# Routing in the logits' PSUM bank, states summed from PSUM and masked on ScalarE, values stored a second time by head, new instruction orders

## The edit

Four things are changed. (1) The logits are no longer copied to SBUF by ScalarE: VectorE reads them in PSUM, keeps their differences, ranks and the selected weights in the rest of the same bank, and takes over the differences from GpSimd. (2) The state is summed over chunks straight from PSUM without a mask, and ScalarE masks the sum in four activations. (3) ScalarE writes the values a second time in the order of the heads, for the state product. (4) Banks, starts, loops and drains of all engines have a new order; the experts' part runs up to two samples later.

```diff
-BANKS = {0: [("WO", -2), ("T1", 3), ("TQ0", 1)], 1: [("F2", -7), ("TQ1", 1)], 2: [("QK0", 1), ("V", 1)],
-         3: [("T5", -7), ("SC0", 0), ("KV1", 1)], 4: [("SC1", 0), ("O0", 0)], 5: [("SC2", 0), ("O1", 0)],
-         6: [("T4", -5), ("SC3", 0), ("KV0", 1)], 7: [("QK1", 1), ("F1", -5), ("SS", -1)]}
+BANKS = {0: [("WO", -2), ("KV0", 1), ("QK1", 2)], 1: [("TQ0", 1), ("F2", -8)],
+         2: [("T4", -7), ("TQ1", 1), ("T1", 3)], 3: [("SC0", 0), ("SS", -1), ("QK0", 2)],
+         4: [("SC1", 0), ("T5", -8), ("KV1", 1)], 5: [("SC2", 0), ("F1", -7)],
+         6: [("SC3", 0), ("O0", 0)], 7: [("V", 1), ("O1", 0)]}
 # FREED
-"V": v_done, "KV0"/"KV1": kvm_done, "F1": lg_done
+"V": vk_done, "KV0"/"KV1": state2_done, "F1": z_done
 # TensorE, state product
-rhs = v[b % 2][C * f:C * f + C, t].rearrange("p (m d n r x) -> p n r x m d", m=2, n=NH, r=2, x=2)
-last = mm(kv_ps[f][C * x:C * x + C, at:at + C], lhsT, rhs[:, n, x])
+first = (2 * n + x) * C
+last = mm(kv_ps[f][C * x:C * x + C, at:at + C], lhsT, vk[b % 2][C * f:C * f + C, t, first:first + C])
 # TensorE, loop
 for i in range(2, 13):
-    project(i + 1, 0); t5(i - 7); t4(i - 5); out_proj(i - 2); project(i + 1, 1); scores(i); base(i - 7)
-    t1(i + 3); f1(i - 5); lora_b(i - 7); values(i + 1); t2(i + 1); inter(i); kv(i + 1)
-    sum_squares(i - 1); pv(i, 0); pv(i, 1)
+    scores(i); values(i + 1); t4(i - 7); out_proj(i - 2); lora_b(i - 9); t5(i - 8); f1(i - 7)
+    t2(i + 1); inter(i); kv(i + 1); sum_squares(i - 1); pv(i, 0); pv(i, 1)
+    project(i + 2, 0); base(i - 8); project(i + 2, 1); t1(i + 3)
 # ScalarE
+def values_by_head(b):
+    for t, rows in enumerate((P, C)):
+        last = act.activation(vk[b % 2][0:rows, t].rearrange("p (s m d) -> p m d s", m=2, d=D),
+                              bank("V")[0:rows, t * E:(t + 1) * E].rearrange("p (m d s) -> p m d s", m=2, d=D), ACT.Copy)
+    last.then_inc(S["vk_done"], 1)
+def same_head(b):
+    act.wait_ge(S["state2_done"], NH * (b + 1))
+    for j in range(4):
+        last = act.activation(state[b % 2][:, :, :, D * j:D * j + D], raw[b % 2][:, :, :, D * j:D * j + D],
+                              ACT.Copy, scale=mine[:, j:j + 1])
+    last.then_inc(S["state_done"], 1)
-def f1_evac(b): act.activation(f1s[b % 2][:], bank("F1")..., ACT.Copy)
 # GpSimd
-def logit_differences(b): pool.tensor_tensor(ldiff[:], lg (along j), lg (along i), ALU.subtract)
 # VectorE, take_state
-dve.tensor_tensor(s[:, 0], even[:, 0], same, ALU.mult)
-dve.tensor_tensor(kvm[:, 1], odd, same, ALU.mult)
-dve.tensor_tensor(kvm[:, 2], even[:, 1], same, ALU.mult)
+for n in range(NH): dve.tensor_copy(s[:, 0, n], even[:, 0, n])
 # then as before s[:, c, n] = s[:, c - 1, n] * cdecay + (kvm before, PSUM now)
 # VectorE, routing: same operations, in PSUM (ldiff_ps, rank_ps, sel_ps) instead of SBUF, and
+dve.tensor_copy(lg[b % 2][:], lg_ps)
+dve.tensor_tensor(ldiff_ps, lg_ps (along j), lg (along i), ALU.subtract)
-dve.scalar_tensor_tensor(out=wsel[p][:], in0=rank[p][:], scalar=2.0, in1=lexp[p][:], op0=ALU.is_lt, op1=ALU.mult)
+dve.scalar_tensor_tensor(out=sel_ps, in0=rank_ps, scalar=2.0, in1=lexp[b % 2][:], op0=ALU.is_lt, op1=ALU.mult)
 # z = f1s * wexp before, f1_ps * wexp now
...
```

More of the change, by code:

```diff
@@ L141, in build @@
         kd = two("kd", [P, NT, H, D])
-        v = two("v", [P, NT, E])
+        v, vk = two("v", [P, NT, E]), two("vk", [P, NT, E])
         vx = two("vx", [P, NT, 2, 2, P])
@@ L146, in build @@
         qdT = two("qdT", [P, NT, NH, 2, C])
-        kvm = sb("kvm", [P, 3, NH, C])
+        raw = two("raw", [P, 3, NH, C])
         state = two("state", [P, 3, NH, C])
@@ L154, in build @@
         gstep, gsign, gmag, gates16 = (t[0:NB].rearrange("p t c -> p (t c)") for t in up2 + up)
-        f1s = two("f1s", [P, NT, NA + NE])
-        lg = [t[:, :, NA:NA + NE] for t in f1s]
+        lg = two("lg", [P, NT, NE])
         lmax = two("lmax", [P, NT])
         lsub, lexp = two("lsub", [P, NT, NE]), two("lexp", [P, NT, NE])
-        ldiff, ahead = sb("ldiff", [P, NT, NE, NE]), sb("ahead", [P, NT, NE, NE])
-        rank, wsel, wexp = (two(n, [P, NT, NE]) for n in ("rank", "wsel", "wexp"))
+        ahead = sb("ahead", [P, NT, NE, NE])
+        wexp = two("wexp", [P, NT, NE])
         wsum, wrec = two("wsum", [P, NT]), two("wrec", [P, NT])
@@ L184, in build @@
         kv_ps = [bank(f"KV{f}") for f in range(2)]
+        f1_ps = bank("F1")[:, 0:NT * (NA + NE)].rearrange("p (t c) -> p t c", t=NT)
+        lg_ps = f1_ps[:, :, NA:NA + NE]
+        routing = bank("F1")[:, NT * (NA + NE):]
+        ldiff_ps = routing[:, 0:NT * NE * NE].rearrange("p (t i j) -> p t i j", t=NT, i=NE)
+        rank_ps, sel_ps = (routing[:, NT * NE * (NE + k):NT * NE * (NE + k + 1)].rearrange("p (t e) -> p t e", t=NT)
+                           for k in range(2))
         def mod_ps(which):
@@ L279, in store_gates @@
                 sp.wait_ge(S["gates_stored"], 16)
+            spread_values(0)
+            load(8)
             store_gates()
             attention_gate(0)
-            spread_values(0)
-            load(8)
             spread_values(1)
             load(9)
+            spread_values(2)
+            load(10)
+            attention_gate(1)
             for i in range(2, 13):
[L289 to L295, removed]
+                store(i - 11)
+                experts_gate(i - 8)
+                attention_gate(i)
+                spread_values(i + 1)
+                load(i + 9)
+            store(2)
+            store(3)
+            store(4)
+            experts_gate(5)
+            experts_gate(6)
+            spread_values(14)
+            store(5)
+            attention_gate(13)
             experts_gate(7)
-            store(5)
+            spread_values(15)
+            attention_gate(14)
             store(6)
-            spread_values(14)
-            attention_gate(12)
+            experts_gate(8)
+            attention_gate(15)
+            experts_gate(9)
             store(7)
[L302 to L306, removed]
             experts_gate(10)
             store(8)
-            attention_gate(15)
+            experts_gate(11)
             store(9)
-            experts_gate(11)
+            experts_gate(12)
             store(10)
-            experts_gate(12)
+            experts_gate(13)
             store(11)
-            experts_gate(13)
             store(12)
             experts_gate(14)
+            experts_gate(15)
             store(13)
-            experts_gate(15)
             store(14)
@@ L609, in _ @@
             pv(1, 1)
+            project(3, 0)
+            project(3, 1)
+            t1(4)
             for i in range(2, 13):
-                project(i + 1, 0)
-                t5(i - 7)
-                t4(i - 5)
+                scores(i)
+                values(i + 1)
+                t4(i - 7)
                 out_proj(i - 2)
[L616 to L622, removed]
+                lora_b(i - 9)
+                t5(i - 8)
+                f1(i - 7)
                 t2(i + 1)
@@ L628, in _ @@
                 pv(i, 1)
-            project(14, 0)
-            t5(6)
-            out_proj(11)
[L633 to L638, removed]
+                project(i + 2, 0)
+                base(i - 8)
+                project(i + 2, 1)
+                t1(i + 3)
+            lora_b(4)
+            scores(13)
+            values(14)
+            t4(6)
+            out_proj(11)
+            t5(5)
+            f1(6)
             t2(14)
-            f1(8)
-            project(15, 0)
+            inter(13)
             kv(14)
-            inter(13)
             sum_squares(12)
@@ L646, in _ @@
             pv(13, 1)
+            project(15, 0)
             project(15, 1)
+            base(5)
+            t4(7)
+            lora_b(5)
+            scores(14)
+            t2(15)
+            values(15)
+            out_proj(12)
+            t5(6)
+            f1(7)
+            inter(14)
+            kv(15)
+            pv(14, 0)
+            pv(14, 1)
+            sum_squares(13)
+            t4(8)
+            base(6)
+            scores(15)
+            t4(9)
+            lora_b(6)
+            out_proj(13)
+            f1(8)
             t5(7)
             base(7)
-            t4(9)
+            inter(15)
             lora_b(7)
-            out_proj(12)
-            scores(14)
-            values(15)
+            t4(10)
             f1(9)
[L656 to L671, removed]
             sum_squares(14)
@@ L674, in _ @@
             pv(15, 1)
-            t4(12)
+            t5(8)
+            out_proj(14)
+            sum_squares(15)
+            f1(10)
+            base(8)
+            t4(11)
+            lora_b(8)
+            t5(9)
+            out_proj(15)
             f1(11)
-            t5(9)
             base(9)
             t5(10)
-            sum_squares(15)
             lora_b(9)
+            t4(12)
+            base(10)
+            f1(12)
+            lora_b(10)
             t4(13)
[L683 to L686, removed]
             t5(11)
+            base(11)
```

(364 more changed lines are left out.)

388 lines of the change are left out of this document (130 added, 258 removed), and 4 rows, old and new, of the table FREED.

## The program it belongs to

```python
mod = (silu(c) @ wmod).reshape(16, 6, 1, 256)          # sa, ca, ga, sb, cb, gb
ga, gb = sign(ga)*max(|ga|, 0.25), sign(gb)*max(|gb|, 0.25)
h = layernorm(x) * (1 + ca) + sa
q, k, v = rotary(h @ Wq), rotary(h @ Wk), h @ Wv       # 16 heads of 16
for each chunk of the sequence:                        # linear attention with decay per head
    out = (q * q_decay) @ state + ((q @ k.T) * dmask) @ v
    state = r_C * state + (k * k_decay).T @ v
x = x + ga * (rms_norm(out) * rms_w) @ Wo
h = layernorm(x) * (1 + cb) + sb
logits = h @ router_w.T                                # 8 experts, the two largest are kept
w = the two largest of softmax(logits), divided by their sum, 0 elsewhere
x = x + gb * (h @ weight.T + 2 * ((h @ lora_A.T) * w) @ lora_B)
```

## Where the time went without the edit

| what | before |
| --- | --- |
| median of 3 runs | 286.87 us |
| profiled execution, its own time | 287.81 us |
| its span, first to last instruction | 285.9 us |
| TensorE busy | 256.4 us (90%) |
| VectorE busy | 228.7 us (80%) |
| GpSimd busy | 186.1 us (65%) |
| ScalarE busy | 169.6 us (59%) |
| mean granted TensorE clock | 0.984 |

### One profiled run, no edit

The page is one execution under the profiler, slowest core; times in us unless marked ns, Lnnn a source line. Parts: engine busy times, 40 slices in busy tenths (PEclk is TensorE's granted clock), DMA queues, the critical chain, the costliest instruction groups (busy, mean ns, idle before and its releaser), DMA issues.

```text
span 285.9 us, 11372 instructions
## 1 busy us (share of the span) xinstructions
PE 256.4 (90%) x4392; PEld 227.8 (80%) x4392; DVE 228.7 (80%) x659; ACT 169.6 (59%) x402; POOL 186.1 (65%) x251
## 2 busy tenths in 40 slices
PE   1599999999999999898989989898999989798562
PEld 1469888889889889888888878887997989798452
DVE  2739987888877999788897879687788989979870
ACT  2647657558686877584756657574652776656310
POOL 2539753748768778587594949486673867776451
PEclk9999999999999999999999999999999999989987
DMA  7970322131231212120201212130221240221312
GB/s 214 361 268 13 93 73 70 40 85 40 57 95 28 89 40 76 39 78 22 67 31 39 76 40 76 39 77 21 77 64 32 57 96 3 76 55 57 106 59 75
DMA packets 26244, 21.45 MB, mean 75 GB/s; under 512 B 3648, under 2 KB 25280, under 8 KB 26192
## 3 DMA queue, kind: packets, MB, share of 16 engines
q1 hardware_dynamic: 24752, 20.51, 25.1%
q10 hardware_dynamic: 1440, 0.22, 0.5%
HBM read 12.31 MB, written 4.23 MB: 58 GB/s over the span
## 4 chain that ended last, share of the span: by engine, by line
PE 74%; issue 10%; DVE 7%; POOL 4%; ACT 2%; ACTq 2%; DMA 1%; POOLq 1%; DVEq 0%
PE ps L327 47%; PE ps L330 16%; PE ps L425 5%; PE ps L383 3%; PE ps L537 2%; DVE pT L1357 2%; ACTq L716 2%; POOL X L1109 1%; POOL h2Tlo L1080 1%; PE ps L503 1%; DVE z L1440 1%; DVE wsel L1422 1%; ACT xn L744 1%; DVE up L1390 1%; POOL rstd L1028 1%
## 5 line engine op out<-in xcount | busy, mean ns | idle before, releaser
L327 PE MATMUL ps<-wqkv_hi,hThi 128*128 128x512 f32 (+1 forms) x128 | 46.4, 362 | 0.0
L327 PE MATMUL ps<-wqkv_lo,hThi 128*128 128x512 f32 (+1 forms) x128 | 43.7, 341 | 0.0
L327 PE MATMUL ps<-wqkv_hi,hTlo 128*128 128x512 f32 (+1 forms) x128 | 43.4, 339 | 0.0
L1357 DVE TENSOR_TENSOR pT<-ps,dmask 128x1024 f32<-128x1024 f32 x32 | 37.7, 1217 | 3.3 <-PE ps L327 3.1
L1046 POOL TENSOR_TENSOR qk<-rotc,rots 128x256 f32<-128x256 f32 x32 | 24.5, 765 | 20.8 <-DVE rots L1307 20.8
L1095 POOL TENSOR_TENSOR rrms<-ms,half 128x2 f32<-128x2 f32 x16 | 11.6, 726 | 34.0 <-DVE ms L1377 34.0
L1028 POOL TENSOR_TENSOR rstd<-ve,half 128x2 f32<-128x2 f32 x32 | 22.3, 698 | 9.5 <-ACT neg L727 9.5
L1109 POOL TENSOR_TENSOR X<-X,up 128x512 f32<-128x512 f32 x16 | 20.6, 1290 | 9.5 <-DVE up L1463 9.4
L327 PEld LDWEIGHTS ps<-wqkv_hi,hTlo 128*128 128x128 f32 x128 | 24.3, 190 | 3.0
L327 PEld LDWEIGHTS ps<-wqkv_hi,hThi 128*128 128x128 f32 x128 | 24.4, 190 | 2.9 <-issue 0.4
L756 ACT ACTIVATE hT<-ps,modT 128x256 f32<-128x256 f32 x32 | 16.3, 561 | 16.4 <-PE ps L383 16.4
(11 more groups left out here) (111 smaller groups left out, 812.5 us busy)
## 6 DMA issues: line engine op xcount, KB each, us to landing
X<-in_x SPq DMA_DIRECT2D x16, 256.0 KB, 4.3
vx<-v SPq DMA_DIRECT2D x64, 64.0 KB, 2.5
out<-X SPq DMA_DIRECT2D x16, 256.0 KB, 2.2
gate_a<-gates_dram SPq DMA_DIRECT2D x16, 128.0 KB, 3.5
gate_b<-gates_dram SPq DMA_DIRECT2D x16, 128.0 KB, 3.6
wmod<-in_wmod SPq DMA_DIRECT2D x1, 1024.0 KB, 11.0
wqkv<-in_wqkv SPq DMA_DIRECT2D x1, 768.0 KB, 7.2
wmod<-in_wmod SPq DMA_DIRECT2D x1, 512.0 KB, 4.2
```

What stands on the lines that cost most here:

```text
L327: return pe.matmul(out, lhsT, rhs, start=start, stop=stop)
L1357: dve.tensor_tensor(pT[t][:].rearrange("p f r n x q -> p (f r) (n x q)"), scores_ps[:, :, t * NH * 2 * C:(t + 1) * NH * 2 * C], dmask[:], ...
```

## Measured

The kernel now needs 6.4% less time.

The changed kernel takes 269.45 us (267.51 to 271.34, four runs) where the kernel before took 287.06 us in the same comparison: a ratio of 0.936, 95% interval 0.924 to 0.948, so 6.4% faster.

A forecast was written before the change was run, and what follows sets the result against it. TensorE was taken to bound the kernel: 256.4 us of work plus about 29.5 us of holes. Gains of 5 + 3 + 1.5 + 1 - 1.5 = 9 us gave 278 us, range 269 to 286 us.

The forecast's parts named there:

- The state product: TensorE's state product: contiguous reads of values by head instead of a stride of eight save 0.2 us per sample, 3 us in all.
- 1.5 us gained on VectorE: VectorE's selection of two experts with operands in PSUM, and dropped masks: 1.5 us, as VectorE is near the limit in the drain.
- 1.5 us lost: Drain: experts' part up to two samples later leaves more there, and F1 stays taken until weighed z is written; 1.5 us charged.
- counter-case: Drain: first expert products wait for the previous sample's whole routing; it grows 12 us, ending at 290 us; slower: chance 0.13.
- The holes before the transposes: Loop, before transposes of q and k: projecting and rotating an iteration earlier removes six 0.79 us TensorE waits, 5.0 us.
- ScalarE hides its new work: ScalarE takes over about 1.4 us of new work per sample, expected to hide.
- The start gives 1 us: Start of the kernel: the reordered start gives about 1 us.

## Looking back

### Why the prediction was too small

The forecast was 278 us, a gain of 9 us; 17.6 us came. The direction was right, the reason of one term was wrong, and two terms were far too small.

**The state product was mis-sized.** The prediction compared it with the inter-chunk product and took 0.2 us per sample, 3 us in all, for making its reads contiguous. It is 0.48 us per sample: the piece of the chain with the state product and part of the sum of squares went from 1.18 to 0.70 us, and the instructions' busy time from 18.1 to 10.5 us, 7.6 us. With the strided reads put back into the changed kernel, it took 274.66 us (0.953 of before instead of 0.936), about 5 us more. The prediction had worked out 0.33 us from its rows and then shaded it; even that was too small, as it rested on 0.51 + 0.34 us for the contiguous piece, which took 0.70. The Trainium skill, page "SBUF — State Buffer", section "Door 1: The DMA port swizzle", gives a reason: full rate needs at least two accesses to one 16-byte line, so four float32 elements are as far as a free stride goes. The stride here is eight elements; 293 against 219 ns per instruction agrees with it.

**The waits for the weighed first product z were netted to nothing.** For the drain the prediction set 1.5 us gained on VectorE against 1.5 us lost, as more of the experts' part is left there. Its counter-case had the drain grow by 12 us, since each first expert product must wait for the routing of the sample before (12 us are two samples at its 6 us, where it names one more). Waits for z were in fact the larger term, but they went away instead of growing. In the kernel before, TensorE waited 7.1 us in the drain for z or its low part. With the new orders, but strided reads, VectorE's masks and routing in SBUF, it was 4.0 us, and in the changed kernel 0.3 us; no first expert product waits there. From the last attention product to the end the three kernels take 43.0, 42.1 and 38.1 us. With only routing's intermediates put back into SBUF it is 42.0 us, so it is routing in PSUM that shortens the drain, by about 4 us in the traces. Part of the 43.0 us is the clock: in the kernel before the granted clock was 0.50 from 249.5 to 252.5 us and from 277 to 280 us, with TensorE busy throughout; by an estimate from these stretches half of their 6 us is lost.

**The holes before the transposes: size right, reason wrong.** The prediction hoped for 5 us from them, since "the rotated q and k are projected only in the same iteration". They had been written 5 us earlier; the transposes waited for a PSUM bank. They took over the bank of the experts' sum, which VectorE frees when it multiplies that sum by its gate, and this gating stood behind routing. In the kernel before, moving that one step ahead of the routing removed the holes and took 283.67 us (ratio 0.983), with projections and rotations where they were. So the term came out at its size for another reason, which is luck.

Routing was late because VectorE's selection of two experts, 16 elements per partition, took 1.4 to 2.1 us in the first eight samples, each time ending 0.03 to 0.05 us after an instruction of GpSimd on 128x128 to 128x512 elements. The Trainium skill, page "SBUF — State Buffer", section "Terms", says that VectorE and GpSimd arbitrate for a shared pair of ports by an exclusive lock, and that the loser blocks fully. The trace agrees for these: the same selection took 0.20 us when it started behind them, and with ranks and result in PSUM it took 0.17 to 0.18 us in all 16 samples, although in 12 of them it lies wholly inside a GpSimd instruction on 128x512 elements. GpSimd's powers on 128x2 elements (0.7 us) did not hold up even the selection from SBUF (0.17 to 0.22 us). With routing in SBUF under the new order the wait in the loop moved to the comparison ahead of the selection (742 ns against 288), where TensorE did not wait for it.

**ScalarE hides its new work: right in the new order only.** ScalarE's busy time rose from 169.6 to 194.1 us, and taking its masks away again left the time where it was (ratio 0.936). But the second copy of the values put into the kernel before gave nothing (289.25 us, ratio 1.000): TensorE saved 6.5 us of work and idled 8.1 us more, 3.8 of them in waits for that copy.

**The start gives 1 us: wrong.** TensorE's idle time in the first 30 us went from 9.9 to 9.8 us, and in the next 30 from 0.2 to 2.2 us.

The main cause, then: TensorE sets the pace, and the change took 8.3 us of work from it, nearly all of it the strided reads of the state product (7.6 us by their rows; 6.3 us came back when they were put back), and 8.0 us of idle time on balance: the six waits for a bank (5.0 us) and 6.3 us of waits for z went, while a hole of 2.05 us and some waits at the start came. The new orders, with the logits read in PSUM, are worth 3.0% (279.62 us; moving one step in the old order gives 1.7% by itself), and the contiguous reads, for which ScalarE's copy found room in that order, 1.7% more. Another 1.7% lies in routing and masks together: the traces put about 4 us of it on routing in PSUM, in the drain, and the times leave the split open.

### What to carry to other kernels

Compare the mean time of matmuls with the same shape: where one group is a third slower, look at its access pattern, and price it by the full difference. A wait that the profile calls "issue" is read from the timeline: list what the waiting step takes, a PSUM bank included, and see which release ends just before it. A saving on the bottleneck engine counts only if the engine that pays for it has room in the order; try the two together. Small VectorE instructions beside long GpSimd ones are worth a look at their single durations: with ranks and result in PSUM the selection here went from up to 2.1 us to 0.18.

### What the runs showed of the hardware

The profiled execution of the changed kernel, of 271.34 us, has a hole of 2.05 us in the middle of an attention product, where the profile shows no wait, and then a slower clock. Windows of the kernel after (clock is the column behind the fifth engine):

```profile
170.00:172.00 2.00, 1.76 (x98) 1.55 (x91) 1.51 (x11) 2.00 (x5) 0.43 (x1) 1.00 0.64 154
172.00:174.00 2.00, 0.19 (x11) 0.19 (x12) 1.28 (x6) 0.64 (x3) 0.89 (x2) 1.00 0.50 155
174.00:176.00 2.00, 2.00 (x19) 1.60 (x15) 0.00 (x0) 1.08 (x2) 0.00 (x0) 0.63 0.22 48
176.00:178.00 2.00, 2.00 (x10) 1.80 (x9) 1.08 (x4) 0.23 (x1) 0.18 (x1) 0.51 0.04 8
```

TensorE stood still for 2.05 us while the other engines worked; behind that the granted clock was 0.63 and 0.51 (0.5 is 1.2 of 2.4 GHz) for about 4 us, and then full. The hole and some 1.7 us lost at the lower level (an estimate from these two rows) add up to the 3.8 us by which this execution was longer; no execution of 267.5 us was profiled, so it is not shown that they lack the hole. The profiled execution with routing in SBUF has a hole of 2.05 us and a clock of 0.50 at the same place. With strided reads the hole there is 0.41 us, with VectorE's masks 1.17 us, and behind these the clock stayed at 1.00; with the orders alone there is none. A 16 KB instruction packet moves at 171.3 to 171.7 us, ahead of the busiest DMA of that stretch, so a late instruction fetch is a candidate; it wasn't tried.
